# Reordered instruction lists in a gated cross-attention and ternary feed-forward block

**Profile.** How to read it: one execution, slowest core, us unless ns; L and a number is a source line. 1 busy time by engine, 2 the same in 40 slices (tenths; PEclk the granted TensorE clock), 3 DMA queues, 4 the chain that set the end, 5 groups by cost and what they waited for, 6 DMA issues and landing times.

```text
span 214.6 us, 2898 instructions
## 1 busy us (share of the span) xinstructions
PE 200.7 (94%) x862; PEld 90.5 (42%) x862; DVE 183.7 (86%) x378; ACT 115.9 (54%) x161; POOL 100.2 (47%) x152
## 2 busy tenths in 40 slices
PE   8766876999999999999999999999999999999993
PEld 7322322444443444444444444444444444444441
DVE  0898979999999999999999989979999899259921
ACT  2169789899599773396062354945243231334320
POOL 2437798934798955779632004427253019100000
PEclk9999579999999999999999999999999999999999
DMA  6999990189907153065236115308751932293692
GB/s 194 423 418 414 403 414 8 24 310 433 389 22 74 28 97 75 0 125 98 56 66 124 28 21 150 98 0 101 224 95 26 229 64 53 42 234 117 124 221 98
DMA packets 47360, 32.84 MB, mean 153 GB/s; under 512 B 40944, under 2 KB 41072, under 8 KB 45808
## 3 DMA queue, kind: packets, MB, share of 16 engines
q1 hardware_dynamic: 47200, 32.51, 53.1%
q10 hardware_dynamic: 144, 0.13, 0.5%
HBM read 18.48 MB, written 4.19 MB: 106 GB/s over the span
## 4 chain that ended last, share of the span: by engine, by line
PE 71%; DMA 11%; ACT 6%; POOL 5%; SPq 3%; issue 2%; DVE 1%; POOLq 0%
PE pD L1048 26%; PE pG L1012 22%; PE pU L1028 19%; DMA stage_b<-in_L_ffn_w_up 10%; PE pA L980 4%; POOL x L544 2%; ACT up_w L730 2%; ACT probs L753 2%; POOL probs L541 1%; DMA xqT<-xq 1%; SPq L388 1%; ACT up_w L736 1%; SPq L383 1%; ACT hid L786 1%; SPq L375 1%
## 5 line engine op out<-in xcount | busy, mean ns | idle before, releaser
L786 ACT ACTIVATE hid<-pG,act_g 128x512 f32<-128x512 f32 x64 | 42.9, 684 | 49.9 <-PE pG L1012 41.6
L1012 PE MATMUL pG<-gate_w,xqT 128*128 128x512 f16 x256 | 62.3, 379 | 2.1 <-ACT kT L749 1.8
L1028 PE MATMUL pU<-up_w,xqT 128*128 128x512 f16 x256 | 61.4, 379 | 0.0
L1048 PE MATMUL pD<-down_w,stage_b 128*128 128x512 f16 x256 | 60.2, 379 | 0.0
L1379 DVE TENSOR_TENSOR hid<-pU,hid 128x512 f32<-128x512 f32 x64 | 42.3, 682 | 8.4 <-ACT hid L786 6.3
L1012 PEld LDWEIGHTS pG<-gate_w,xqT 128*128 128x128 f16 x256 | 24.7, 98 | 33.6 <-issue 4.5
L1028 PEld LDWEIGHTS pU<-up_w,xqT 128*128 128x128 f16 x256 | 24.9, 98 | 31.7 <-issue 1.7
L1048 PEld LDWEIGHTS pD<-down_w,stage_b 128*128 128x128 f16 x256 | 25.0, 98 | 30.6 <-issue 0.6
L608 POOL TENSOR_SCALAR stage_b<-hid,inv 128x1024 f16<-128x1024 f32 x11 | 14.2, 1295 | 19.7 <-DVE inv L1397 19.7
L1388 DVE TENSOR_REDUCE am<-hid 128x1 f32<-128x1025 f32 x16 | 19.4, 1210 | 0.1
L1384 DVE TENSOR_REDUCE hid<-hid 128x1 f32<-128x1024 f32 x16 | 19.2, 1203 | 0.0
(11 more groups left out here) (106 smaller groups left out, 243.6 us busy)
## 6 DMA issues: line engine op xcount, KB each, us to landing
stage_a<-in_L_ffn_w_gate SPq DMA_DIRECT2D x4, 1024.0 KB, 11.4
stage_b<-in_L_ffn_w_up SPq DMA_DIRECT2D x4, 1024.0 KB, 17.4
stage_a<-in_L_ffn_w_down SPq DMA_DIRECT2D x4, 1024.0 KB, 11.5
stage_b<-in_x SPq DMA_DIRECT2D x2, 1024.0 KB, 12.0
out<-x SPq DMA_DIRECT2D x8, 256.0 KB, 2.4
out<-stage_b SPq DMA_DIRECT2D x8, 256.0 KB, 2.2
ctx_s<-in_ctx SPq DMA_DIRECT2D x4, 256.0 KB, 10.2
x<-in_x SPq DMA_DIRECT2D x2, 512.0 KB, 5.2
```

The source lines that it names most:

```text
L786: act.activation(hid[:, t % NH, n * 512:(n + 1) * 512], pG[c % NG][:, :], ACT.Silu, scale=act_g[:, t:t + 1]).then_inc(silu_done, 1)
L1012: ins = pe.matmul(pG[c % NG][:, :], xqT[:, t // TILES % 2, t % TILES, k, :], gate_w[:, n, k, :], start=k == 0, stop=k == KD - 1)
L1028: ins = pe.matmul(pU[c % NU][:, :], xqT[:, t // TILES % 2, t % TILES, k, :], up_w[:, n, k, :], start=k == 0, stop=k == KD - 1)
L1048: ins = pe.matmul(pD[t % ND][:, :], hidT[:, t % 2, k, :], down_w[:, k // KD, k % KD, :], start=k == 0, stop=k == KI - 1)
```

**Timings so far.**

| | us |
|---|---|
| time, median of 3 runs | 216.35 (216.2 to 216.39) |
| the profiled execution's span | 214.6 |
| TensorE busy | 200.7 (94%) |
| VectorE busy | 183.7 (86%) |
| ScalarE busy | 115.9 (54%) |
| GpSimd busy | 100.2 (47%) |

**Task.**

```python
def _L0_xattn_ref(q, k, attn_mask, key_padding_mask, qc_score, Wq, bq, Wk, bk):
    scores = (q @ Wq.T + bq) @ (k @ Wk.T + bk).T * H ** -0.5
    scores = scores * qc_score
    return softmax(where(attn_mask | key_padding_mask, -inf, scores))

def _qlinear(x, w):
    ws = mean(abs(w)) + EPS;  wq = clip(round(w / ws), -1, 1)
    xs = max(abs(x), -1) / 127 + EPS;  xq = clip(round(x / xs), -128, 127)
    return xq @ wq.T * xs * ws

x = x + tanh(g_xattn) * _L0_xattn_ref(ctx, ctx, mask, pad, layernorm(x), ...)
h = silu(_qlinear(layernorm(x), w_gate)) * _qlinear(layernorm(x), w_up)
x = x + tanh(g_ffn) * _qlinear(h, w_down)
```

**Modification.** No step's arithmetic is changed and none changes its engine. The lists of all five queues are put in another order over their whole length, and `up_scales` gets a wait of its own. At the start, the bound of gate chunk 0 and the copies of the transposed tiles 0 and 1 move ahead of steps that stood before them, ScalarE's `k_copy` steps and its SiLU table load move, and the loads are ordered anew. The core of the diff, for the start of each list:

```diff
 # loads (SyncE)
+            load_masks()
             load_ctx(1)
-            load_masks()
             ...
+            load_ctx(2)
+            load_x(2)
+            load_w(1, 0)
+            load_w(1, 1)
             load_ctx(3)
-            load_ctx(2)
-            load_w(1, 0)
-            load_x(2)
-            load_w(1, 1)
             load_w(1, 2)
 # GpSimd
             def up_scales(p):
                 t0, t1 = pair(p)
+                pool.wait_ge(xs_done, p + 1)
...
+            mask(0)
             rstd(0)
-            mask(0)
-            mask(1)
             exp_bias(0)
 # ScalarE
+            silu_table()
+            k_copy(2)
+            weight_abs(1, 0)
             q_copy(2)
-            weight_abs(1, 0)
             weight_abs(1, 1)
-            k_copy(2)
             centre(2)
+            k_copy(3)
             centre(3)
+            q_copy(3)
             weight_abs(1, 2)
-            k_copy(3)
+            silu(0, 0)
             weight_abs(1, 4)
-            q_copy(3)
-            silu(0, 0)
             silu(1, 0)
-            weight_round(1, 1)
             silu(0, 1)
             silu(1, 1)
+            weight_round(1, 1)
 # TensorE
             gate(0, 0)
             score(6)
+            gate(1, 0)
+            gate(0, 1)
             weight_sum(1)
-            gate(1, 0)
             transpose_x(2)
-            gate(0, 1)
             gate(1, 1)
 # VectorE
             score(4)
-            copy_xT(1)
+            copy_xT(0)
+            weight_bound(0, 0)
             stats2(2)
             stats2(3)
             stats1(5)
-            copy_xT(0)
+            inverse_std2(0)
+            copy_xT(1)
             score(5)
-            weight_bound(0, 0)
-            inverse_std2(0)
+            absmax_x(2)
             weight_bound(0, 1)
```

More of the change, by code:

```diff
@@ L469, in _ @@
-            transpose_hidden(10, 0)
-            store(6)
-            store(7)
             transpose_hidden(10, 1)
             transpose_hidden(9, 1)
+            transpose_hidden(10, 0)
+            transpose_hidden(11, 0)
+            store(6)
             transpose_x(14)
+            transpose_hidden(12, 1)
+            store(7)
+            store(8)
             transpose_x(15)
-            transpose_hidden(11, 0)
+            transpose_hidden(11, 1)
+            store(9)
+            transpose_hidden(12, 0)
@@ L683, in _ @@
             std2(4)
+            gate_scales(4)
+            scale_out(3)
+            scale_out(4)
+            residual1(11)
+            quantise_x(9)
+            up_scales(4)
             std2(5)
[L685 to L688, removed]
+            scale_out(5)
+            rstd(4)
             gate_scales(5)
-            rstd(4)
+            up_scales(5)
+            quantise_hidden(6, 1)
             exp_bias(4)
-            scale_out(5)
-            quantise_hidden(6, 1)
             valid_sums(4)
             residual1(12)
+            std2(6)
             quantise_hidden(8, 0)
@@ L853, in _ @@
             silu(5, 1)
+            weight_round(2, 1)
             silu(5, 2)
             silu(5, 3)
+            silu(6, 0)
+            silu(6, 1)
+            silu(6, 2)
             exp(8)
@@ L879, in _ @@
             silu(9, 1)
+            silu(9, 2)
+            silu(9, 3)
             quantise_x(11)
             quantise_hidden(6, 0)
-            silu(9, 2)
-            silu(9, 3)
+            silu(10, 0)
+            silu(10, 1)
+            silu(10, 2)
             exp(12)
@@ L1076, in _ @@
             score(6)
+            gate(1, 0)
+            gate(0, 1)
             weight_sum(1)
-            gate(1, 0)
             transpose_x(2)
-            gate(0, 1)
             gate(1, 1)
+            gate(0, 2)
+            transpose_x(3)
+            gate(1, 2)
             score(7)
-            transpose_x(3)
-            gate(0, 2)
-            gate(1, 2)
             up(0, 0)
@@ L1088, in _ @@
             gate(0, 3)
-            gate(1, 3)
+            score(8)
             up(0, 1)
             up(1, 1)
+            gate(1, 3)
             gate(2, 0)
-            score(8)
             up(0, 2)
@@ L1152, in _ @@
             gate(7, 1)
-            up(6, 2)
-            up(6, 3)
-            gate(7, 2)
+            score(12)
             down(2, 3)
-            gate(7, 3)
             up(7, 0)
+            up(7, 1)
             down(3, 0)
             down(3, 1)
+            gate(7, 2)
+            up(7, 2)
             down(3, 2)
-            up(7, 1)
-            up(7, 2)
             down(4, 0)
+            up(7, 3)
             down(3, 3)
+            score(13)
+            gate(7, 3)
+            gate(8, 0)
@@ L1166, in _ @@
+            up(8, 0)
+            gate(8, 1)
+            gate(8, 2)
             down(4, 1)
+            up(8, 1)
+            up(8, 2)
             down(4, 2)
-            down(4, 3)
-            gate(8, 0)
-            gate(8, 1)
-            up(7, 3)
-            gate(8, 2)
-            score(13)
-            gate(8, 3)
-            gate(9, 0)
+            gate(8, 3)
+            up(8, 3)
+            gate(9, 0)
+            gate(9, 1)
+            score(14)
+            up(9, 0)
+            up(9, 1)
@@ L1176, in _ @@
+            down(4, 3)
+            gate(9, 2)
+            gate(9, 3)
+            score(15)
+            gate(10, 0)
+            up(9, 2)
             down(5, 0)
-            up(8, 0)
-            up(8, 1)
-            gate(9, 1)
-            gate(9, 2)
+            gate(10, 1)
+            gate(10, 2)
+            up(9, 3)
             down(5, 1)
-            score(14)
-            up(8, 2)
-            up(8, 3)
-            gate(9, 3)
-            gate(10, 0)
-            score(15)
-            up(9, 0)
@@ L1189, in _ @@
             down(6, 0)
-            gate(10, 1)
-            up(9, 1)
+            up(10, 0)
             down(5, 2)
-            up(9, 2)
-            up(9, 3)
-            up(10, 0)
             down(5, 3)
+            down(6, 1)
+            down(6, 2)
+            gate(10, 3)
             up(10, 1)
             up(10, 2)
-            gate(10, 2)
-            gate(10, 3)
-            down(6, 1)
-            down(6, 2)
-            up(10, 3)
             gate(11, 0)
             gate(11, 1)
+            down(6, 3)
@@ L1206, in _ @@
+            down(7, 0)
+            down(7, 1)
+            gate(11, 2)
+            down(7, 2)
+            up(10, 3)
             up(11, 0)
             up(11, 1)
-            down(6, 3)
-            gate(11, 2)
             up(11, 2)
             gate(11, 3)
-            down(7, 0)
+            down(7, 3)
             up(11, 3)
-            down(7, 1)
-            down(7, 2)
-            down(7, 3)
-            up(12, 0)
+            down(8, 0)
             gate(12, 0)
-            gate(12, 1)
@@ L1220, in _ @@
-            up(12, 1)
-            down(8, 0)
-            gate(12, 2)
-            gate(12, 3)
             down(8, 1)
             down(8, 2)
+            gate(12, 1)
+            up(12, 0)
+            gate(12, 2)
             down(8, 3)
+            gate(12, 3)
+            up(12, 1)
             up(12, 2)
             up(12, 3)
+            gate(13, 0)
+            down(9, 0)
+            gate(13, 1)
+            down(9, 1)
             up(13, 0)
-            down(9, 0)
-            down(9, 1)
@@ L1232, in _ @@
-            gate(13, 0)
-            gate(13, 1)
-            up(13, 1)
             gate(13, 2)
             down(10, 0)
+            down(9, 2)
             gate(13, 3)
-            down(9, 2)
+            down(9, 3)
+            up(13, 1)
             up(13, 2)
+            down(10, 1)
+            down(10, 2)
             up(13, 3)
+            down(10, 3)
+            down(11, 0)
             up(14, 0)
-            down(9, 3)
-            down(10, 1)
             gate(14, 0)
+            up(14, 1)
@@ L1245, in _ @@
             gate(14, 1)
-            down(10, 2)
-            down(10, 3)
-            up(14, 1)
-            down(11, 0)
-            down(11, 1)
+            gate(14, 2)
             up(14, 2)
             up(14, 3)
-            gate(14, 2)
+            down(11, 1)
             gate(14, 3)
+            gate(15, 0)
+            down(11, 2)
+            down(11, 3)
             up(15, 0)
-            gate(15, 0)
+            down(12, 0)
+            gate(15, 1)
             up(15, 1)
             up(15, 2)
-            gate(15, 1)
@@ L1260, in _ @@
-            up(15, 3)
-            down(11, 2)
-            down(11, 3)
+            down(12, 1)
+            down(12, 2)
             gate(15, 2)
             gate(15, 3)
-            down(12, 0)
-            down(12, 1)
-            down(12, 2)
+            up(15, 3)
             down(13, 0)
@@ L1534, in _ @@
             absmax_hidden(0, 1)
+            product(2, 0)
+            product(3, 0)
             stats2(5)
             centre(4)
-            product(2, 0)
             absmax_x(4)
             absmax_x(5)
+            product(2, 1)
             reciprocal_scale(0)
-            product(3, 0)
```

(215 more changed lines are left out.)

312 lines of the change are left out of this document (131 added, 181 removed).

**Forecast.** The prediction took TensorE to be without room from the first gate group on. From 216.35 us it took 1.5 us for the earlier start and added 0.2 us for bubbles: 215.05 us, between 213.3 and 217.2 us.

**Effect.** The kernel now needs 1.0% less time.

The changed kernel takes 214.01 us (213.63 to 214.03), the kernel before 216.28 us beside it: a ratio of 0.9897, with an interval of 0.9882 to 0.9912. It is 2.27 us faster; 1.3 us were forecast. The profiled execution's span falls from 214.6 to 212.2 us.

A forecast was written before the change was run, and what follows sets the result against it.

The forecast's parts named there:

- The time falls by what the start of the dense stretch gains, less any new bubble: TensorE, nine tenths busy or more from the first gate group to the tail: an earlier start there shortens the time, less bubbles.
- 0.2 us were set aside for new bubbles: TensorE's dense stretch: the new order was expected to lose about 0.2 us to new bubbles.
- The last key copy of ScalarE comes 2.7 us earlier, and the first gate group with it: ScalarE's start: about 0.65 + 2.0 us less work ahead of the copy, which could end near 32 us and releases the group.
- 1.5 us of the gain are kept up to the dense stretch: Start of TensorE's dense stretch: 1.5 us of the 2.7 us gained by the key copy were counted.
- What holds the rest back is the up weights' rounding on GpSimd, about 1 us earlier: Ahead of the first up group: GpSimd's rounding of the first up chunk, 38.57 to 40.55 us, expected about 1 us earlier.
- The later lists could open bubbles of 2.5 us: Rival, dense stretch: gate or down groups waiting for a later SiLU, product or quantised half, ending at 217.4 us; slower 0.26.

**Why the prediction was right, and where its steps were not.**

The main cause of the 2.27 us: TensorE's first up group starts 2.19 us earlier (43.11 to 40.92 us), and from there to the end TensorE has no room in either kernel. In ten profiled kernels with first up groups between 40.8 and 46.4 us, the span less that start was 171.3 to 172.0 us, with the old later lists as with the new. What makes the start earlier is not one step but several that depend on each other.

- *The time falls by what the start of the dense stretch gains, less any new bubble.* This held, but that stretch begins at the first up group and not, as was said, at the first gate group: in the changed kernel TensorE still waits 1.19 and 0.87 us between the two, which lie 10.08 us apart instead of 8.38 us. And 0.2 us were set aside for new bubbles, and there were none: from the first up group to the last residual step it is 168.25 us before and 168.10 us after.
- *The last key copy of ScalarE comes 2.7 us earlier, and the first gate group with it.* The mechanism held, the size did not: the group started 3.89 us earlier, at 30.84 us. Besides the centring step and the sum of weights that were counted, the key copy before it (0.57 us from start to next start) had also moved ahead, and the second sum of up weights started at 27.51 us instead of 28.27 us, where it had waited 0.95 us for its load.
- *1.5 us of the gain are kept up to the dense stretch.* This is the mis-sized term: 2.19 us were kept. They are 0.97 us by which the third transpose came earlier, 0.86 us for a gate group that moved in front of it into time in which TensorE waits anyway, and 0.36 us of gaps behind it that fell away. The share kept came out nearly as forecast (2.19 of 3.89 us, against 1.5 of 2.7 us), but by luck: it was not derived from a row, and the step named for it was the wrong one, as the next point shows.
- *What holds the rest back is the up weights' rounding on GpSimd, about 1 us earlier.* It came 0.54 us earlier (38.57 to 38.03 us), and the first up group hardly waited for it: its bound ended at 40.74 us, the group started at 40.92 us. What held TensorE last was the quantising of the third tile on GpSimd (0.87 us of waiting at 37.01 us), at the end of a chain that begins with the first mask and that the prediction did not name. How much of that chain's lead comes from loading the masks earlier, and how much from the second mask's later place, was not tested apart.
- *The later lists could open bubbles of 2.5 us.* They did not: with the new order up to the first up groups and the old one behind, the profiled span was 212.4 us against 212.2 us. That kernel's median of 214.60 us is still 0.6 us over the changed one's 214.01 us, and its ten runs fell into two clusters, near 214.3 and near 216.5 us; why is open.

The runs show that the gain hangs on the lists together. ScalarE's start alone left the kernel before at 215.97 us, though it had the first gate group 1.56 us earlier. ScalarE's and TensorE's starts together took 217.00 us, because a gate group then waited 1.90 us for VectorE to bound its weights. The loads', GpSimd's and VectorE's starts together took 220.56 us. In the other direction, one step put back in the changed kernel gave back more than everything: the last key copy alone 2.7 us (216.72 us), one mask of 1.26 us on GpSimd 2.95 us (216.96 us), one gate group behind the third transpose 3.6 us (217.65 us). These losses do not add up to the gain, and none of them is that step's share of it.

Those losses are larger than the moved steps, and the rows say why: a longer pause or a shift leaves TensorE at half clock when the gate groups come. With the gate group put back, TensorE paused 2.22 and 0.86 us, the granted clock was 0.50 from 38 to 42 us, and 12 matmuls took 5.32 us, where 8 take 1.89 us at full clock. With the mask put back, the third transpose came 1.76 us later for a mask of 1.26 us, as the bias behind it ran beside a step of VectorE and took 1.17 us instead of 0.20 us; the eight matmuls that follow the transpose then took 3.14 us instead of 1.89 us. The profiles of all five kernels with something put back (VectorE's or TensorE's start, the gate group, the key copy, the mask) show such a stretch between 34 and 44 us, with windows at 0.50 to 0.59. In the changed kernel the clock is 1.00 from 28 us on, and in the kernel before from 30 us on. So the half clock makes up much of what a single step out of place costs, which the prediction did not have in it; that it is any part of the 2.27 us is not shown.

**What to carry to other kernels.**

Where one engine is full from some point to the end, look for the last wait ahead of that point and count what stands between that wait and the full stretch; a group that moves in front of the wait is worth its full length there (0.86 us here). Hand-ordered lists of several engines are one schedule: half of a new order can be slower than either whole one, so test them together, and take single steps out of the new order to see what it depends on, not to add up its parts. Filling a pause of TensorE is worth more than the pause when the clock falls behind it.

**What the runs showed of the hardware.**

The granted clock in the windows has two levels, 1.00 and 0.50 (values between are windows that hold both), that is 2.4 and 1.2 GHz. With the last key copy put back, after a pause of 3.35 us, the first gate group of four matmuls took 1.74 us and the score behind it 1.91 us, instead of 1.02 us each. With one mask put back on GpSimd, TensorE's waits ahead of the third transpose were as in the changed kernel (1.20 and 0.86 us), only 1.8 us later, and still eight matmuls behind it took 3.14 us: the waits alone do not tell whether the clock falls. The Trainium skill, "TensorE: Matmul & The Clock Gate", section "What's actually happening", has the clock set by how busy the engine has been, at half rate or in full; the two levels agree with these windows.

Steps of VectorE and of GpSimd hold each other up. In the kernel before with ScalarE's and TensorE's new starts alone, two of VectorE's bounds came at 39.19 us while GpSimd rounded from 37.87 to 39.84 us, and the first took 1.20 us, where the up weights' bounds in the same kernel took 0.68 us; its gate group started at 40.45 us. It also goes the other way: in the changed kernel a bound started at 27.33 us, just ahead of GpSimd's two gate roundings, and these took 4.35 us instead of 3.91 us, and the quantising of the third tile took 1.13 us instead of 0.69 us behind the start of another bound. The Trainium skill, "SBUF — State Buffer", section "Who interferes with whom", calls the pair of ports that the two engines share an exclusive lock: against an instruction of VectorE in a two-port mode, whichever engine issues first has it for the whole instruction and the other blocks. The lengths here agree, but no row shows the mode of an instruction. In the changed kernel the gate chunks' four bounds took 0.68 to 0.80 us, in the kernel before 0.67 to 0.95 us, so shorter bounds are a small part of the gain at most, and the longer quantising gives about 0.4 us back.
